# An attention and mixture-of-experts kernel: the first shared product, the rounding of batch 4 and the order of the weight halves are moved

## The diff under test

No operation is added or removed; the order is changed on four engines. TensorE does `shared_up(0)` right behind the first two `gate_logits`, `attention(3)` ahead of the gate products of tiles 2 and 3, and later shared products one place earlier. VectorE rounds batch 4 (index 3) before `attend(2)` and does `slots(0)` and `shared_mul(0)` earlier. ScalarE rounds the upper weights in the order of their loads (0 to 15, `HI_UPS`) instead of 8 to 15 and then 0 to 7, and does `normalise(B + 3)` and the first `shared_silu` earlier; VectorE's remainders keep the old order. In the expert steps VectorE makes weight remainders at the end of the step instead of ahead of the product `h`. GpSimd places the first rows before the third and fourth `root`.

```diff
--- before.py
+++ after.py
@@ -39,6 +39,7 @@
 
 WIDE = DC * UP
 UPS = tuple(range(RAW, E)) + tuple(range(RAW))
+HI_UPS = tuple(range(E))
 LO_AT = {-1: 1, **{s: 2 - s % 2 for s in range(RAW)}, **{s: 1 for s in range(RAW, E - 1)}}
 LO_LATER = tuple((part, e) for e in range(RAW + 2, E) for part in ("up", "down")) + tuple(("up", e) for e in range(RAW))
 LAST_BATCH = SHK * (B - 1)
@@ -345,10 +346,14 @@
                             base=0, pattern=[[-1, E], [1, E]], channel_multiplier=0).then_inc(consts_made, 1)
             root(B)
             root(B + 1)
+            pool.wait_ge(blanked, 16)
+            pool.wait_ge(slots_made, 1)
+            place(0, 0)
+            place(0, 1)
             root(B + 2)
-            pool.wait_ge(blanked, 16)
-            place_batch(0)
+            place(1, 0)
             root(B + 3)
+            place(1, 1)
             for b in range(1, B):
                 place_batch(b)
             pool.wait_ge(spill_made, 1)
@@ -431,41 +436,41 @@
             keep_xT(0)
             keep_xT(1)
             normalise(B + 1)
+            down_hi(0)
+            shared_silu(0)
             keep_xT(2)
             keep_xT(3)
-            down_hi(0)
+            down_hi(1, 2)
             normalise(B + 2)
-            down_hi(1, 2)
-            shared_silu(0)
-            down_hi(3)
+            shared_silu(1)
             keep_xT(4)
             keep_xT(5)
+            down_hi(3)
+            normalise(B + 3)
             down_hi(4, 5)
-            up_hi(8)
-            shared_silu(1)
-            normalise(B + 3)
-            up_hi(9)
+            up_hi(0)
             shared_silu(2)
+            up_hi(1)
             keep_xT(6)
             keep_xT(7)
-            up_hi(10, 11)
+            up_hi(2, 3)
             shared_silu(3)
             act.wait_ge(chosen_made, B)
             a.activation(logits, logits_ps, ACT.Copy).then_inc(logits_kept, 1)
             down_hi(6, 7)
-            up_hi(12, 13, 14)
+            up_hi(4, 5)
             shared_silu(4)
-            up_hi(15, 0)
+            up_hi(6, 7)
             shared_silu(5)
-            up_hi(1, 2)
+            up_hi(8, 9)
             shared_silu(6)
             down_hi(8, 9, 10)
-            up_hi(3)
+            up_hi(10)
             shared_silu(7)
             down_hi(11)
-            up_hi(4)
+            up_hi(11)
             shared_silu(8)
-            up_hi(5, 6, 7)
+            up_hi(12, 13, 14, 15)
 
             def step(s):
                 if exists(s + 2):
@@ -579,7 +584,7 @@
                 moments(B + b)
 
             def up_lo(e):
-                dve.wait_ge(hi_up_made, UPS.index(e) + 1)
+                dve.wait_ge(hi_up_made, HI_UPS.index(e) + 1)
                 if raw(e):
                     dve.wait_ge(up_done, e + 1)
                 c = up_cols(e, WMAIN)
@@ -716,18 +721,18 @@
             attend(1)
             attended_moments(1)
             choose(0)
+            round_ctx(3)
+            round_x(3)
+            slots(0)
             attend(2)
             attended_moments(2)
-            slots(0)
-            round_ctx(3)
-            round_x(3)
-            choose(1)
+            shared_mul(0)
             attend(3)
             attended_moments(3)
+            choose(1)
+            shared_mul(1)
             slots(1)
-            shared_mul(0)
             choose(2)
-            shared_mul(1)
             slots(2)
             down_lo(0)
             shared_mul(2)
@@ -766,9 +771,6 @@
                         dve.wait_ge(xT_hi_made, n + 1)
                         v.tensor_tensor(xT_lo[:, n % 2, :], xT_ps[n % 2][:, 0:D], xT_hi[:, n % 2, :].bitcast(F32),
                                         ALU.subtract).then_inc(xT_split, 1)
-                for _ in range(LO_AT.get(s, 0)):
-                    part, e = next(later)
-                    (up_lo if part == "up" else down_lo)(e)
                 if exists(s + 1):
                     n = s + 1
                     dve.wait_ge(silu_made, n + 1)
@@ -781,6 +783,9 @@
                     dve.wait_ge(hT_hi_made, s + 1)
                     v.tensor_tensor(hT_lo[:, s % 2, :], hT_ps[:, 0:D], hT_hi[:, s % 2, :].bitcast(F32),
                                     ALU.subtract).then_inc(hT_split, 1)
+                for _ in range(LO_AT.get(s, 0)):
+                    part, e = next(later)
+                    (up_lo if part == "up" else down_lo)(e)
 
             def destinations(h, tiles):
                 dve.wait_ge(meta_loaded[h], 16)
@@ -789,7 +794,7 @@
 
             for s in range(-2, MAXT + 1):
                 step(s)
-                if s == 2:
+                if s == 1:
                     destinations(0, slice(0, E))
                 if s == E:
                     destinations(1, slice(E, MAXT))
@@ -917,22 +922,22 @@
             turn_t(1)
             gate_logits(0)
             gate_logits(1)
+            shared_up(0)
+            prefix(0)
             attention(2)
-            prefix(0)
             turn_t(2)
             turn_t(3)
+            attention(3)
             gate_logits(2)
             gate_logits(3)
-            shared_up(0)
-            attention(3)
-            prefix(1)
+            shared_up(1)
             turn_t(4)
             turn_t(5)
+            prefix(1)
             gate_logits(4)
             gate_logits(5)
-            shared_up(1)
+            shared_up(2)
             prefix(2)
-            shared_up(2)
             turn_t(6)
             turn_t(7)
             gate_logits(6)
```

## What the kernel has to compute

```python
q = round_fp8(layernorm(x)); c = round_fp8(ctx)          # one scale each
x = x + einsum("bmk,bkn->bmn", q, c) + mask
t = layernorm(x).reshape(-1, 256)                         # 1024 tokens
scores = softmax(t @ gate_w.T)                            # 16 experts
weights, indices = top_k(scores, 2)
for e in range(16):
    y += (silu(t @ w1[e].T) * (t @ w3[e].T)) @ w2[e].T * w_e   # w_e: its weight or 0
z = (silu(t @ sw1.T) * (t @ sw3.T)) @ sw2.T               # shared
out = x + y + z
```

## The kernel as it stood

| | before |
|---|---|
| time, median of 3 (lowest to highest) | 165.97 us (165.43 to 166.09) |
| profiled execution: its time, its span | 166.02 us, 164.3 us |
| TensorE busy | 125.3 us (76%) |
| VectorE busy | 112.3 us (68%) |
| ScalarE busy | 94.9 us (58%) |
| GpSimd busy | 87.3 us (53%) |

### Its profile

How to read it: one execution, slowest core, us unless ns; L and a number is a source line. 1 busy time by engine, 2 the same in 40 slices (tenths; PEclk the granted TensorE clock), 3 DMA queues, 4 the chain that set the end, 5 groups by cost and what they waited for, 6 DMA issues and landing times.

```text
span 164.3 us, 2762 instructions
## 1 busy us (share of the span) xinstructions
PE 125.3 (76%) x737; PEld 102.4 (62%) x737; DVE 112.3 (68%) x319; ACT 94.9 (58%) x261; POOL 87.3 (53%) x119
## 2 busy tenths in 40 slices
PE   0255051999934999988899999998999999987720
PEld 0124021676723788857567788887999999966510
DVE  1888999798705358986989687778656555423594
ACT  3363992457518287858586555655776666657000
POOL 6799204247773527058785787667444444462000
PEclk9999999999997599999999999999999999999995
DMA  4899999999999962341223345632343320000973
GB/s 165 255 412 370 233 262 274 287 384 397 407 395 404 402 248 72 101 50 34 64 65 96 96 129 126 175 96 83 115 120 92 76 79 1 4 0 8 355 277 128
DMA packets 21359, 30.14 MB, mean 183 GB/s; under 512 B 7288, under 2 KB 15676, under 8 KB 21216
## 3 DMA queue, kind: packets, MB, share of 16 engines
q1 hardware_dynamic: 17328, 24.68, 45.6%
q0 software_dynamic: 4016, 5.29, 12.1%
HBM read 20.43 MB, written 13.33 MB: 206 GB/s over the span
## 4 chain that ended last, share of the span: by engine, by line
PE 33%; SPq 22%; DVE 16%; DMA 13%; issue 7%; ACT 5%; POOL 1%; DVEq 0%; POOLq 0%; ACTq 0%
SPq L238 12%; PE bank L998 9%; DMA hi_raw<-weights_dram 8%; SPq L239 6%; DVE w_lo L586 5%; PE bank L869 4%; DMA lo_raw<-y_pairs 4%; PE bank L882 3%; PE bank L987 3%; PE bank L1011 3%; PE bank L976 3%; DVE x L685 2%; DVE q_ctx L779 2%; ACT xT L477 2%; ACT w_hi L371 1%
## 5 line engine op out<-in xcount | busy, mean ns | idle before, releaser
L325 POOL DMA_INDIRECT y_pairs<-mx,ints x31 | 33.0, 1064 | 23.9 <-ACT mx L499 16.2
L869 PE MATMUL bank<-r,sw 128*128 128x256 f32 (+1 forms) x96 | 26.5, 428 | 1.2 <-DVE h_plain L600 1.2
L998 PE MATMUL bank<-w_hi,xT 128*128 (+1 forms) x92 | 24.0, 342 | 0.6 <-DVE w_lo L586 0.6
L307 POOL DMA_INDIRECT x_slots<-r x16 | 16.8, 1048 | 10.9 <-DVE r L631 6.5
L319 POOL DMA_INDIRECT x_slots<-r,ints x14 | 17.2, 1231 | 9.8 <-DVE r L658 5.9
L869 PEld LDWEIGHTS bank<-r,sw 128*128 128x128 f32 (+1 forms) x96 | 19.0, 205 | 5.5 <-DVE h_plain L600 2.0
L767 DVE TENSOR_TENSOR xT<-bank,xT 128x256 fp32r<-128x256 f32 x23 | 9.8, 425 | 11.0 <-ACT xT L477 11.0
L371 ACT ACTIVATE w_hi<-lo_raw 128x704 fp32r<-128x704 f32 x16 | 11.9, 781 | 6.9 <-DMA hi_raw<-weights_dram 6.7
L779 DVE TENSOR_TENSOR q_ctx<-q_ctx,bank 128x176 f32<-128x176 f32 x31 | 10.4, 336 | 7.8 <-ACT q_ctx L484 7.8
L484 ACT ACTIVATE q_ctx<-bank 128x176 f32<-128x176 f32 x31 | 9.8, 318 | 10.2 <-PE bank L998 7.3
L493 ACT ACTIVATE q_ctx<-q_ctx 128x48 f32<-128x48 f32 x31 | 7.5, 243 | 13.7 <-DVE q_ctx L779 11.3
(11 more groups left out here) (139 smaller groups left out, 327.9 us busy)
## 6 DMA issues: line engine op xcount, KB each, us to landing
lo_raw<-weights_dram SPq DMA_DIRECT2D x16, 480.0 KB, 12.3
x_slots<-lo_raw SPq DMA_DIRECT2D x1, 4144.0 KB, 21.2
xg<-x_slots SPq DMA_DIRECT2D x31, 128.0 KB, 2.1
hi_raw<-weights_dram SPq DMA_DIRECT2D x16, 128.0 KB, 12.7
lo_raw<-y_pairs SPq DMA_DIRECT2D x4, 512.0 KB, 5.2
sw<-shared_dram SPq DMA_DIRECT2D x1, 1088.0 KB, 23.7
x<-x_dram SPq DMA_DIRECT2D x4, 256.0 KB, 3.1
r<-context_dram SPq DMA_DIRECT2D x2, 512.0 KB, 6.7
```

The costliest lines, as they stand in the source:

```text
L307: pool.indirect_dma_start(x_slots, bass.IndirectOffsetOnAxis(ap=pos[:, i, k:k + 1], axis=0), r1[:, i, :], None, bounds_check=MAXT * P - 1, ...
L325: pool.indirect_dma_start(y_dram, bass.IndirectOffsetOnAxis(ap=dest_of[:, j:j + 1], axis=0), yo[:, j % YSLOT, :], None, bounds_check=TOPK ...
L869: last = mm(up_ps[n % 2][0:m, part * S:(part + 1) * S], sw[:, w0:w0 + m], xT_all[:, b, c, :], start=(c == 0), stop=(c == DC - 1))
L998: last = mm(to, half[:, n % 2, c * P:(c + 1) * P], wt[:, bass.ds(e * row + c * UP, UP)], start=(q == 0), stop=(q == 3 * DC - 1))
```

## Timing with the edit

The kernel now needs 4.2% less time.

The changed kernel takes 158.66 us, median of 4 (158.23 to 159.17), beside 165.70 us of the kernel before (165.38 to 166.09): a ratio of 0.9575, 95% interval 0.953 to 0.9621. That is 7.04 us less. The profiled execution took 159.07 us, with a span of 157.3 us (164.3 us before).

What follows compares the result with a forecast made beforehand. The prediction took the front to be bound by a wait for expert 8's weights: 165.97 us less 5.2 (front) and 0.5 (expert steps), plus 1 given back, is about 161.3 us, between 158.8 and 164.3 us.

Steps and rivals of the forecast that it cites:

- the term of the expert steps: Expert steps: the 0.88 us remainder leaves the way of product h, saving an estimated 0.5 us in all.
- The term of the front: Front, TensorE's path: up to 3.39 us of idle time and 1.79 us of shared product removed, about 5.2 us.
- the wait for weights: Front, ScalarE: idle 5.37 us before expert 8's rounding, holding up the first shared silu and last normalisation; the change removes it.
- The stated risk: Front: rounding batch 4 delays the third attended sum, and later weights may be waited for; some 1 us back.

## Looking back

### Why the prediction was right in direction and wrong in size

The main cause: ScalarE no longer stands 5.37 us before expert 8's weights with the work of all engines behind it, and VectorE's weight remainders no longer stand ahead of the product h in the expert steps. With these two parts alone (upper halves in landing order, remainders at the end of the step) the kernel took 156.66 us, 8.78 us less than before; the whole change took 158.66 us, 7.04 us less. The other moves of the front cost 2.0 us.

- That the change makes the kernel faster, by about 4.4 us to 161.3 us, was right in direction; the time fell 2.6 us further, to 158.66 us, just under the range's 158.8 us.
- The failed step is the term of the expert steps: "TensorE's own work nearly fills those steps", so about 0.5 us for taking the remainder away from h. It measured 2.66 us: the tiles' part of the span fell from 66.35 to 63.69 us. With the later remainders alone the kernel took 162.18 us, 2.87 us less, with the tiles at 63.70 us. TensorE showed 15.29 us busy in 16 us of those steps and was not what set their length: five of them took 2.33 us each, in a chain of waits from ScalarE's copy through the 0.88 us remainder and h back to the copy, where TensorE's own work takes 1.99 us, and 2.00 us each after the change. These five gave 1.7 us and the step to the third tile 0.8 us; the rest nearly cancels, as one step now waits for a late remainder. The ends of TensorE's instructions are modelled in the profile, and the chain told what the busy share did not.
- The term of the front, 5.2 us of regained idle time and clock less 1 us given back, came to 4.78 us in the trace, near the forecast of 4.2 us, but as the difference of two larger numbers, so that the nearness is in part luck. With the landing order alone the start of the last shared product before the tiles moved 7.06 us forward (74.42 to 67.36 us) and the kernel took 159.43 us; these starts are of one execution each, and the kernel with the later remainders alone, whose front has the old order, had it at 72.95 us. The forecast had left out TensorE's second wait behind the late weights (1.36 us, for ScalarE's copy) and the gate products at the lower clock (1.89 us in place of 1.06 us). The rest of the moves gave back 2.28 us.
- That the wait for weights held up the last normalisation and the shared products was right. In the kernel before, ScalarE was idle 5.37 us before one rounding while the input of the normalisation behind it was there from 43.5 us; with the landing order alone the upper half starts without a wait, at 43.42 us in place of 48.49 us. ScalarE's and VectorE's queues are strict first in, first out, by the Trainium skill, "PSUM — Partial Sum Buffer", section "Engine vs sequencer instructions". The trace of the kernel before agrees, with those 5.37 us.
- The worth of the landing order depends on what else is done: 5.62 us alone, 2.0 us beside the other moves (160.62 us with the old order put back, and 1.53 us at the start of the last shared product before the tiles). The change also does the last normalisation ahead of the first upper half, which takes that normalisation out of the wait in another way.
- The stated risk, that the rounding of batch 4 on VectorE delays the third attended sum, was right in kind; the price of about 1 us was too low, as the other moves of the front come to 2.0 us together. The chain of the changed kernel shows the way: VectorE rounds batch 4 from 32.7 to 36.0 us and then works out the first slots, so that the third attended sum starts at 36.80 us (32.50 us with the landing order alone). GpSimd now also places the first rows ahead of the root for the third normalisation and takes it at 40.31 us, though its input was there at 39.00 us. The normalisation starts at 41.59 us in place of 36.37 us, and TensorE idles 2.83 us for it. How the 2.0 us are shared between rounding and placing is open; neither was run by itself.
- The early first shared product is not in that chain. With it placed ahead of the third attention, and no other move of the front, the kernel took 161.73 us beside 156.66 us without it, 5.07 us more. The product of 3.7 us there holds back the third attended sum and the rounding of batch 4 behind it, and the fourth attention waits 4.21 us. In the whole change batch 4 is rounded earlier and that wait is gone; that this is why the moves cost 2.0 us and not 5.07 us is argued from the trace.
- The clock: in the stretch of 43.2 to 48.5 us it was granted at 0.52 in the changed kernel, after TensorE had been idle 2.83 us for the third normalisation, and at 1.00 with the landing order alone. A shared product of 96 columns took 3.37 us at the one and 1.95 us at the other. The Trainium skill, "TensorE: Matmul & The Clock Gate", section "What's actually happening", states that the clock passes half or all of its pulses by how busy TensorE was shortly before. The trace of the changed kernel agrees, with 0.50 from 44 to 48 us and 1.00 from 52 us.

### What to carry to other kernels

Where several loads arrive in a row, let each in-order engine take them in the order of arrival; one early request for a late piece stops everything behind it, on other engines too. Read the length of a loop's step from the chain of waits, not from the busy share of its busiest engine, and put work that nobody waits for behind the work that the next engine needs. When an engine shows a gap, fill it with work from off the chain only if that work fits the gap: a product of 3.7 us ahead of the operation that feeds the chain cost 5.07 us. And when several moves are made at once, follow the chain of the new kernel into its new gap before one of them is blamed: here it led to the rounding on VectorE and the placing on GpSimd.

### What the runs showed of the hardware

A wait does not cost only its own length on TensorE. With the early product TensorE idled 4.21 us up to 41.72 us, the granted clock was 0.77 from 36 to 40 us and 0.50 from 40 to 48 us, and the next shared product took 3.76 us, where it took 1.97 us without the early product; the start of the last shared product ahead of the tiles came 5.77 us later (67.29 to 73.06 us).

A granted clock of 1.00 early in these profiles is no measurement. The traces hold no record of the clock before about 35 to 41 us, where the windows read 1.00; yet the first shared product, which starts at 31.2 to 36.0 us, takes 3.50 to 3.76 us in all eight kernels, about as long as the 3.76 us at 0.50 and not the 1.97 us at 1.00.

And the tiles' time hardly noticed how the front ended: it was 63.69 to 63.75 us in all five kernels with the later remainders and 66.29 to 66.35 us in the three without, whatever came before.
